# Cross-attention sums one step later, and three stages' weight preparation moved into earlier stages

## What was changed

1. Cross attention: the value sums of a pair are issued one step later (two steps behind the scores), VectorE's normalisation moves ahead of the copy of the sums, and the output projections move to later slots.
2. FP4: the weights are loaded in the stage before, the first two tiles of x are quantised in the weight block, 12 units of keys and values stay beside the weights instead of 15, and each tile's transposes are issued earlier.
3. Integer weights are loaded, quantised, transposed and kept during the mixture's early shared tiles (in the second expert's buffer, whose own load then waits), and the maximum of x is taken tile by tile in local attention.
4. Ternary weights are loaded, summed and clipped in the integer gate-and-up block, and transposed in the two gating blocks.

```diff
@@ cross attention, walk
+                    if slot in (6, 9):
+                        fill(b - 1, "o", slot // 9)
+                    elif slot == 11:
                         fill(b - 1, "n", 0)
-            for g in range(ALL_PAIRS + 1):
+            for g in range(ALL_PAIRS + 2):
...
-                if g >= 1:
-                    weigh(g - 1)
+                if g >= 2:
+                    weigh(g - 2)
@@ cross attention, VectorE: turn(g), weigh(g)
+                if g + 1 < ALL_PAIRS:
+                    normalise(g + 1)
             def weigh(g):
                 b, p = divmod(g, PAIRS)
-                if g + 1 < ALL_PAIRS:
-                    normalise(g + 1)
@@ first stage, SyncE
+            core.fp4_weights.load(sp)
+            kv.load(sp, 2)
@@ FP4 weight block
-KV_WEIGHTS = 15
+KV_WEIGHTS = 12
-                for w, name in enumerate(("L0_ffn_w_gate", "L0_ffn_w_up")):
-                    sp.dma_start(nat[:, w, 0:FT - 1, :], ...).then_inc(w_in[w], 16)
...
+                for n in range(2):
+                    quant_x.find_max(dve, n, core.xn[:, n, :])
...
+                    quant_x.multiply(dve, n, xq[:, n, :])
-                make(0, 10)
+                make(0, 9)
                 turn(0, 4)
+                make(9, 10)
+                turn(4, 8)
                 make(10, 12)
-                turn(4, 8)
-                make(12, 15)
@@ FP4 tiles, TensorE
                 for t in range(TILES):
                     if t + 1 < TILES:
-                        turn_x(t + 1, (t + 1) % 2)
                         gate_up(t + 1, (t + 1) % 2)
                     make(t, "a")
                     turn_h(t, t % 2)
                     down(t, t % 2)
+                    if t + 2 < TILES:
+                        turn_x(t + 2, t % 2)
                     make(t, "c")
@@ mixture, SyncE
+            for w, name in enumerate(("L2_ffn_w_gate", "L2_ffn_w_up", "L2_ffn_w_down")):
+                sp.dma_start(int_w[w].rearrange("p (n k) -> p n k", k=ins[name].shape[1]), ...)
             weights(0, 0)
+            sp.wait_ge(next_ps, first_part[3])
             weights(1, 1)
@@ mixture, TensorE
+            def turn_int(w):
+                pe.wait_ge(int_ready, w + 1)
+                for g, (blocks, _) in enumerate(int_parts(w), first_part[w]):
+                    if g >= 2:
+                        pe.wait_ge(next_copied, g - 1)
+                    for j, src in enumerate(blocks):
+                        last = nc.tensor.transpose(next_banks[g % 2][:, j * P:(j + 1) * P], src, core.ident[:, :])
+                    last.then_inc(next_ps, 1)
...
+                if t in (5, 6, 7):
+                    turn_int(t - 5)
             pe.wait_ge(slots_ready, 1)
+            pe.wait_ge(next_copied, first_part[3])
@@ mixture, VectorE
-            for t in range(4, EARLY):
-                early(t)
+            int_max(0)
+            early(4, lambda: int_scale(0), lambda: divide_and_round(0))
+            int_multiply(0)
...
+            early(6, lambda: int_scale(2), lambda: divide_and_round(2))
+            int_multiply(2)
+            early(7)
+            early(8)
@@ local attention, VectorE finish(b)
+                for t in (2 * b, 2 * b + 1):
+                    dve.wait_ge(norm.done, t + 1)
+                    nc.vector.tensor_reduce(core.next_weights.x_max[:, t:t + 1], core.xn[:, t, :], AX.X, ALU.max, ...)
@@ integer feed-forward, first block
-                nc.vector.tensor_reduce(xmax[:, :], core.xn[:, :, :].rearrange("p t d -> p (t d)"), AX.X, ALU.max, ...)
+                nc.vector.tensor_reduce(xmax[:, :], core.next_weights.x_max[:, :], AX.X, ALU.max)
-                for w in range(3):
...
-            def _(pe):
-                transpose_weights(nc, pe, None, parts, ps, core.ident[:, :], ready, filled, copied)
@@ integer gate and up
+            def ternary(w):
+                act.wait_ge(clipped, w + 1)
+                nc.scalar.activation(tern[:, w, :], nat[:, w, :], ACT.Identity, bias=minus_magic[:, :])
...
+                if u in (13, 15, 17):
+                    ternary((u - 13) // 2)
...
+                if u in (5, 6, 7):
+                    bit_sum(u - 5)
+                if u == 9:
+                    bit_scale()
+                if 10 <= u <= 15:
+                    bit_clip((u - 10) // 2, u % 2)
@@ integer gating, both phases
+                    if t % 2 == 1:
+                        copy_next(t // 2)
...
+                for g, (blocks, _) in enumerate(parts):
+                    if g >= 2:
+                        pe.wait_ge(copied, g - 1)
+                    for j, src in enumerate(blocks):
+                        last = nc.tensor.matmul(next_ps[g % 2][:, j * P:(j + 1) * P], src, ident16[:, :],
+                                                start=True, stop=True)
+                    last.then_inc(filled, 1)
@@ ternary feed-forward, first block
-                for w in range(3):
-                    dve.wait_ge(w_in[w], 16)
-                    nc.vector.tensor_reduce(part[:, w:w + 1], nat[w][:, :], AX.X, ALU.add, ...)
...
-                transpose_weights(nc, pe, None, parts, ps, ident16[:, :], ready, filled, copied)
```

More of the change, by code:

```diff
@@ L229, in later @@
     return not isinstance(t, int) or t >= 2
[L232 to L245, removed]
 class Banks:
@@ L691, in multiply, with __init__, load @@
                                      ALU.mult).then_inc(self.ready, 1)
+class Fp4Weights:
+    def __init__(self, nc, ins, ctx):
+        self.ins = ins
+        self.ff = ins["L0_ffn_w_gate"].shape[0]
+        st = Stage(nc, ctx, "f4n")
+        self.nat = st.sb("nat", [P, 2, -(-self.ff // P), D])
+        self.down_in = st.sb("down_in", [P, 2, self.ff])
+        self.w_in = [st.sem(f"w_in{j}") for j in range(3)]
+    def load(self, sp):
+        rows, full = self.ff // P, self.ff // P * P
+        for w, name in enumerate(("L0_ffn_w_gate", "L0_ffn_w_up")):
+            sp.dma_start(self.nat[:, w, 0:rows, :], self.ins[name][0:full, :].rearrange("(r p) k -> p r k", p=P)
+                         ).then_inc(self.w_in[w], 16)
+            sp.dma_start(self.nat[0:self.ff - full, w, rows, :], self.ins[name][full:self.ff, :]
+                         ).then_inc(self.w_in[w], 16)
+        sp.dma_start(self.down_in[:, :, :], self.ins["L0_ffn_w_down"].rearrange("(r p) k -> p r k", p=P)
+                     ).then_inc(self.w_in[2], 16)
 def stage_fp4_ffn(nc, core, ins):
@@ L714, in stage_fp4_ffn @@
             kv_ps = [st.ps(f"kv_ps{j}", [P, 512]) for j in range(2)]
-            padded, w_in = st.sem("padded"), [st.sem(f"w_in{j}") for j in range(4)]
+            padded = st.sem("padded")
             filled, copied = st.sem("filled"), st.sem("copied")
@@ L865, in stage_fp4_ffn @@
                 for where in "abc":
-                    if unit < kv.ALL and where in ("ac" if t < 0 else "abc" if t % 2 else "ab"):
+                    if unit < kv.ALL and where in ("ac" if t < 0 else "abc" if t % 4 else "bc"):
                         units[t, where] = unit
@@ L1133, in walk @@
                     between(b, 2 * s)
-                if g >= 1:
+                if 1 <= g <= ALL_PAIRS:
                     turn(g - 1)
@@ L1377, in stage_moe @@
     ADDED = (2, 3, 3, 3, 2, 2, 1)
+    next_w = core.next_weights
+    BLOCK, WMAX = 32, 7.0
+    INT_FT = next_w.int_wdT.shape[1]
+    INT_N = INT_FT * D
+    NB = INT_N // BLOCK
     BUFS = 6
@@ L1416, in stage_moe @@
         y = st.sb("y", [P, D])
+        pieces = [w13[:, 1, 0, :, :].rearrange("p k f -> p (k f)"), w13[:, 1, 1, :, :].rearrange("p k f -> p (k f)"),
+                  w2[:, 1, :, :].rearrange("p k d -> p (k d)")]
+        int_w = [piece[:, 0:INT_N] for piece in pieces]
+        amax, ws, wr = (st.sb(n, [P, NB]) for n in ("amax", "ws", "wr"))
         ps_g, ps_u = ([st.ps(f"ps_{n}{c}", [P, 512]) for c in range(2)] for n in "gu")
@@ L1431, in stage_moe @@
         late_h = [st.sem(f"late_h{c}") for c in range(2)]
+        int_in, int_ready = [st.sem(f"int_in{w}") for w in range(3)], st.sem("int_ready")
+        next_ps, next_copied = st.sem("next_ps"), st.sem("next_copied")
         y_out, listed_out = st.sem("y_out"), st.sem("listed_out")
@@ L1434, in stage_moe, with int_parts @@
         block = ctx.enter_context(nc.Block())
+        def int_parts(w):
+            if w < 2:
+                return [([int_w[w][:, n * D + kt * P:n * D + (kt + 1) * P] for n in range(r0, r0 + 3)],
+                         next_w.int_wT[:, w, kt, r0 * P:(r0 + 3) * P])
+                        for kt in range(KD) for r0 in range(0, INT_FT, 3)]
+            ff = INT_FT * P
+            return [([int_w[2][:, n * ff + kt * P:n * ff + (kt + 1) * P] for n in range(2)],
+                     next_w.int_wdT[:, kt, :]) for kt in range(INT_FT)]
+        next_banks = (ps_l, ps_x)
+        sizes = [len(int_parts(w)) for w in range(3)]
+        first_part = [sum(sizes[:w]) for w in range(4)]
         def bound(eng, e):
@@ L1629, in store_y, with copy_next @@
```

(127 more changed lines are left out.)

182 lines of the change are left out of this document (62 added, 120 removed).

## The program it belongs to

```python
def fp4_quant_dequant(x):                     # L0 feed-forward, blocks of 16, x and weights
    scale = jnp.maximum(jnp.max(jnp.abs(xb), axis=-1, keepdims=True) / 6.0, 1e-12)
    idx = jnp.searchsorted(_MID, jnp.abs(xb / scale))
    return (_GRID[idx] * jnp.sign(xb / scale) * scale).reshape(shape)
...
sim = jnp.einsum('bihd,bjhd->bhij', q, k) * scale        # L1 cross attention, 16 heads of 64
attn = jax.nn.softmax(jnp.where(mask, sim, neg), axis=-1)
out = jnp.einsum('bhij,bjhd->bihd', attn, v)
...
top_v, top_i = jax.lax.top_k(probs, K)                   # L1 mixture, 8 experts, top 2, plus shared experts
...
def lpbq_dequant(w):                          # L2 integer feed-forward, 4-bit weights, blocks of 32
    s = jnp.maximum(jnp.max(jnp.abs(wb), axis=-1, keepdims=True) / qmax, 1e-12)
    return (jnp.clip(jnp.round(wb / s), -qmax - 1.0, qmax) * s).reshape(O, I)
x = act_qdq(x)                                # one scale over the whole tensor, also for up, gate, products
...
def _weight_quant(w):                         # L3 ternary feed-forward
    scale = 1.0 / jnp.clip(jnp.mean(jnp.abs(w)), 1e-05)
    return jnp.clip(jnp.round(w * scale), -1.0, 1.0) / scale
x = x + jnp.tanh(g_xattn[0]) * _L0_xattn_ref(_layernorm(x), ctx_1024, ctx_1024)
x = x + jnp.tanh(g_ffn[0])   * _L0_ffn_ref(_layernorm(x), ...)    # FP4
x = x + jnp.tanh(g_xattn[1]) * _L1_xattn_ref(...)                 # cross attention
x = x + jnp.tanh(g_ffn[1])   * _L1_ffn_ref(...)                   # mixture
x = x + jnp.tanh(g_xattn[2]) * _L2_xattn_ref(...)                 # local attention
x = x + jnp.tanh(g_ffn[2])   * _L2_ffn_ref(...)                   # integer
x = x + jnp.tanh(g_xattn[3]) * _L3_xattn_ref(...)                 # scan
x = x + jnp.tanh(g_ffn[3])   * _L3_ffn_ref(...)                   # ternary
```

## Baseline

| what | before |
|---|---|
| median of three executions | 2323.43 us |
| the profiled execution | 2327.65 us, span 2325.9 us, mean granted clock 0.919 |
| busy share of the span | TensorE 81%, VectorE 56%, ScalarE 36%, GpSimd 11% |
| FP4 weight block, about 59 to 107 us | TensorE 39.08 of 55 us busy in 59:114 |
| FP4 tiles | about 114 to 362 us |
| cross attention | about 362 to 742 us |
| mixture | about 742 to 1375 us |
| local attention | about 1375 to 1555 us |
| integer feed-forward | weight block from 1556.29, first tile at 1589.96, gate and up to 1681, gating to 1764 |
| ternary feed-forward | weight block from 2182.42, first tile at 2222.94, end 2325.9 |

### Its profile

One profiled execution on the slowest core, in us unless ns is written; L12 is line 12 of the kernel. 1 busy time (PEld: TensorE's weight loads), 2 busy tenths in 40 slices (PEclk: granted clock), 3 DMA queues, 4 the chain that ended last, 5 costly groups with the idle time before them and its releaser, 6 DMA issues. The chain is left out here.

```text
span 2325.9 us, 39670 instructions
## 1 busy us (share of the span) xinstructions
PE 1885.9 (81%) x13712; PEld 1522.1 (65%) x13713; DVE 1304.5 (56%) x4699; ACT 827.7 (36%) x2239; POOL 265.5 (11%) x435
## 2 busy tenths in 40 slices
PE   8789997888887959999999978967806869999255
PEld 6456665666655959999999866854505757777123
DVE  7667665666775311111111244775486369999756
ACT  3323334545543101111111016843475224444155
POOL 2001112000000050000000443310001300000210
PEclk9899999999999979999999988988957979999589
DMA  3301111110001620231220102110000311111101
GB/s 127 115 36 46 46 50 62 53 57 37 37 37 34 243 75 16 77 133 57 101 79 23 54 26 94 54 43 0 0 0 0 96 43 41 33 44 22 54 1 36
DMA packets 104573, 126.99 MB, mean 55 GB/s; under 512 B 31840, under 2 KB 83560, under 8 KB 102632
## 3 DMA queue, kind: packets, MB, share of 16 engines
q1 hardware_dynamic: 93272, 109.35, 14.0%
q0 software_dynamic: 3072, 8.39, 1.1%
q10 hardware_dynamic: 8080, 7.35, 1.0%
HBM read 86.39 MB, written 34.54 MB: 52 GB/s over the span
## 5 line engine op out<-in xcount | busy, mean ns | idle before, releaser
L1655 DVE TENSOR_TENSOR me_h<-me_sg,me_ps_u 128x512 f32<-128x512 f32 x106 | 72.5, 686 | 311.1 <-PE me_ps_u L1497 273.6
L1618 ACT ACTIVATE me_sg<-me_ps_g 128x512 f32<-128x512 f32 x106 | 63.3, 597 | 411.4 <-PE me_ps_g L1497 354.0
L1258 ACT ACTIVATE ca_e<-ca_scored,ca_neg_max 128x256 f32<-128x256 f32 x256 | 127.2, 499 | 139.0 <-DVE ca_neg_max L1317 139.0
L1497 PE MATMUL me_ps_g<-me_x_turned,me_w 128*128 128x128 f32 x1184 | 144.5, 275 | 0.5 <-ACT me_x_turned L1622 0.5
L1497 PE MATMUL me_ps_u<-me_x_turned,me_w 128*128 128x128 f32 x1184 | 144.3, 275 | 0.0
L1497 PEld LDWEIGHTS me_ps_g<-me_x_turned,me_w 128*128 128x128 f32 x1184 | 140.7, 192 | 3.1 <-issue 1.4
L1504 PE MATMUL me_ps_y<-me_w,me_h 128*128 128x256 f32 x592 | 140.0, 379 | 0.0
L1497 PEld LDWEIGHTS me_ps_u<-me_x_turned,me_w 128*128 128x128 f32 x1184 | 138.2, 192 | 0.0
L1317 DVE CUSTOM_DVE_ANT_0 ca_scored<-ca_main,ca_mask_add 128x256 f32<-128x256 f32 x256 | 93.2, 420 | 45.2 <-PE ca_main L1198 45.2
L2769 ACT ACTIVATE sc_y_all<-ss_v 128x16 f32<-128x16 f32 x256 | 60.9, 238 | 159.1 <-DVE ss_v L2832 159.0
L1504 PEld LDWEIGHTS me_ps_y<-me_w,me_h 128*128 128x128 f32 x592 | 106.8, 190 | 11.4
(11 more groups left out here) (434 smaller groups left out, 4425.5 us busy)
## 6 DMA issues: line engine op xcount, KB each, us to landing
me_w<-in_L_ffn_w_e SPq DMA_DIRECT2D x24, 1024.0 KB, 8.9
ss_gb<-scan_g_band SPq DMA_DIRECT2D x15, 512.0 KB, 3.7
ca_k_list<-kv_out SPq DMA_DIRECT2D x28, 256.0 KB, 2.4
ca_v_list<-kv_out SPq DMA_DIRECT2D x28, 256.0 KB, 2.4
moe_x_list<-me_zeros SPq DMA_DIRECT2D x1, 5248.0 KB, 21.4
me_x_tile<-moe_x_list SPq DMA_DIRECT2D x38, 128.0 KB
moe_y_list<-me_y ACTq DMA_DIRECT2D x37, 128.0 KB, 1.7
ca_kT<-ca_k_list SPq DMA_DIRECT2D x4, 1024.0 KB, 5.0
```

The source lines that it names most:

```text
L1258: nc.scalar.activation(e[:, g % 3, e_, it, :], scored[:, g % 2, e_, it, :], ACT.Exp, scale=-1.0, bias=neg_max[:, g % 2, n:n + 1], accum_ou ...
L1497: last = nc.tensor.matmul(ps[:, j * P:(j + 1) * P], w[:, n, kt, f:f + P], x[:, kt, :], start=(kt == 0), stop=(kt == KD - 1))
L1618: nc.scalar.activation(sg[:, c, :], ps_g[c][:, :], ACT.Silu).then_inc(done, 1)
L1655: nc.vector.tensor_tensor(h[:, c, :, :].rearrange("p j n -> p (j n)"), sg[:, c, :], ps_u[c][:, :], ALU.mult).then_inc(done[c], 1)
```

## Timing with the edit

The kernel now needs 5.7% less time.

The changed kernel takes 2191.98 us (median; 2188.34 to 2195.85) where the kernel before took 2324.63 us beside it (2321.08 to 2330.48): a ratio of 0.9427, 95% interval 0.9413 to 0.9441, or 133 us less.

What follows compares the result with a forecast made beforehand. Stages run one after another, so gains add, with TensorE setting cross attention's pace: -48 - 30 + 12 - 26 + 5 + 1 - 20 = -106, or 2217 us, shaded to 2222, range 2188 to 2262.

Steps and rivals of the forecast that it cites:

- the mixture: Mixture stage: 36 transposes come onto a busy TensorE, 9.4 us, and some waits between two banks; +12 us.
- Cross attention: Cross attention: TensorE sets the pace and idles 62 us ahead of the value sums, waiting for transposes' copies; 48 us gone.
- Ternary weights: Ternary block loses its sums, clips and transposes, the 26.8 us in which TensorE waited for the ternary weights; 26 us gone.
- Integer weights: Integer weight block of 33.7 us: a small maximum, its reduction and a block's end remain, about 4 us; 30 us gone.
- The way to the other side: Unrolled code and transfers in the mixture starve engines for instructions, and cross attention turns VectorE-bound; about 2335 us, slower 0.02.
- Its other half: Second part of the way to the other side: cross attention turns VectorE-bound with no gain.
- FP4: FP4 stage: weights' wait of 7.49 us and about 10 more go, three moved units +6, earlier transposes about 9 back; -20 us.
- Gate and up, and gating: Integer gate-and-up and gating blocks: the ternary weights' work adds to nearly full engines; +5 us.
- Local attention: Local attention: the per-tile maxima cost +1 us.
- The 5 us taken off for caution: Whole kernel: 2217 us shaded to 2222, since gains in tightly coupled pipelines rarely come whole.

## Afterwards

### Why the prediction was right, and which terms were mis-sized

The prediction was a gain that adds up stage by stage, 106 us by its terms, shaded to 2222 us. The measured 2192 us lie inside its range of 2188 to 2262, close to the low end; the gain was 133 us. The way it comes about, stage by stage, was right, but the forecast is 30 us too slow, and most of that is one term, the mixture, which had the wrong sign: with the others as they were measured and the mixture as predicted, the time would have been some 21 us longer. That this error and most of the smaller ones stayed inside the range, 4 us from its end, is in part luck. The main cause of the outcome is the order in cross attention: with that order alone put back, the kernel took 2244.93 us, so it is worth 53 of the 133 us. The rest is spread over the other moves, by the traces (whose spans differ by 138 us) 33.5 us ahead of the ternary tiles, 24.6 us around the integer weights, 23.4 us in the FP4 stage and its neighbours, and 8.7 us in the mixture, less 4.9 us in local attention. Of these, only 7 of the 33.5 us and the causes in the mixture were isolated by runs.

- Cross attention, predicted 48 of the 62 us in which TensorE waited for copies ahead of the value sums: right in mechanism, measured 52. Those waits went to zero, and 13.3 us came back as waits of the transposes for normalised values. TensorE is busy for 313 us in a stretch of 328 now; it is the bound, as predicted, and VectorE with 254 us is not.
- Ternary weights, predicted 26 us from TensorE's wait for them: measured 33.5. The 7 us that were missed are GpSimd's. The old block had a reduction over partitions in it, and the first tile then waited for GpSimd's next operation (6.73 us of "issue" in the chain of waits). With one unused reduction of 0.43 us put back into the changed kernel, it took 2201.23 us, 9 us more, of which 7 lie in this stage; the pauses were 7.04 us ahead of the reduction and 7.60 us behind it. The prediction read that block's TensorE and not its GpSimd. The Trainium skill, GPSIMD Engine Reference, section Instruction dispatch, says that the first call to a freshly loaded kernel of GpSimd pays about 6 us with no instruction to show for it. The pauses here are 7.0 to 7.6 us; whether a load of code fills them no run shows.
- Integer weights, predicted 30 us with 4 us left: measured 24.6 us. The trace points to the same pause: with the block all but empty, its one reduction over partitions started 7.65 us behind GpSimd's last operation, and the first tile came 7.4 us behind the maximum, not 4. In the old block such a pause (8.79 us) lay under VectorE's arithmetic. The rest, 1.7 us, is the end of local attention, 14.8 us from its last exponential to this block before and 16.5 us now, with the maxima in it. Neither was isolated.
- The mixture, predicted 12 us slower: measured 8.7 us faster (9.7 less 1.0). This was the worst term, 21 us off, and it failed in what it took for granted: the price of the transposes was right (the same transposes alone, on the kernel before, cost 9 us), but the standstill beside them, while GpSimd issues the 32 scatters that sort the tokens (TensorE idle for 26 us in a stretch of 60), has no term in the sum. It all but goes when these issues are not back to back. With VectorE's integer work alone added to the kernel before, the kernel took 2310.06 us and was 12 us faster (ratio 0.9948); with eight memsets of 0.86 us between GpSimd's issues and nothing else, it took 2306.89 us and was 15 us faster (ratio 0.9936). Both leave 6.5 to 7 us of the 26. In the standstill TensorE waited for a product of VectorE, which started 18.4 us behind its last input, and that for an operation of ScalarE, 7.8 us behind its input. What held these two up while the issues ran is not shown.
- The way to the other side that the prediction named was this same standstill with the wrong sign: more work and transfers in the mixture starving the engines of instructions for longer. The work it feared was what eased it, and that instructions were lacking is not shown: VectorE and TensorE went on 10 us ahead of the next packet of the instruction queues. Its other half, cross attention bound by VectorE, did not come either (254 of 328 us busy).
- FP4, predicted 20 us: measured 23.4 (9.0 up to the first tile, 14.4 from there to cross attention's first exponential). The split was off. The load's wait did go, but VectorE then had to wait 2.78 us for ScalarE, and the quantisation of the two tiles of x stands ahead of the first tile as it did, so the block gave 9 and not 17.5 us; in the tiles the waits for the transposed x (13.1 us before) are gone, and TensorE's granted clock over them is 0.99 where it was 0.96, so three units more fit into less time. Which part each piece of this has was not isolated.
- Gate and up, and gating, predicted 5 us for the work put into them: measured 0. TensorE was busy for 87.6 of 89 us in gate and up before and after, while VectorE rose from 45.8 to 59.1 us; there was room.
- Local attention, predicted 1 us for the maxima: measured 4.9. VectorE has 4.3 us more to do there and TensorE's granted clock is 0.94 where it was 0.97; which of the two costs the time stays open.
- The 5 us taken off for caution, since gains in coupled pipelines rarely come whole, were not needed: with cross attention's order put back, the kernel took 53 us more, where that stage alone had gained 52.

### What to carry to other kernels

Moving a consumer one pipeline step later is worth most of the idle time that its engine shows ahead of it (here 52 of 62 us), as long as the engine that feeds it has spare time: read it as the group's "idle before". When a block is emptied, look at every engine in it, GpSimd above all: pauses of 7 us around its reduction over partitions were hidden only under other work. And where a profile calls a gap "issue", look in the program for what the instruction waits for, and in the other engines' timelines for what ended just ahead of it: here TensorE's gap of 23.5 us was a wait for VectorE, and VectorE was late while GpSimd issued a steady row of scatters. Slowing that row down made the kernel faster.

### What the runs showed of the hardware

- While GpSimd issued a row of 32 indirect transfers, one every 1.27 us, at 105 GB/s, an operation of ScalarE started 7.8 us behind its input and one of VectorE 18.4 us behind its last input, and TensorE, which waited for that one, stood still for 23.5 us in one piece. With a memset of 0.86 us behind every fourth issue, TensorE's idle time in 805:865 fell from 25.6 to 6.5 us. That pauses between the issues cure it is measured; why the engines were late is not shown. The instruction queues had no packet from 825 to 862 in the kernel before, but the engines went on at 852, and with the pauses there was none in 827:853 while TensorE was busy for 19.7 of 26 us. The Trainium skill, Runtime: NRT & Kernel Launch, section Instruction fetch mechanics, says that each sequencer fetches blocks of 256 instructions through a queue of its own, and that the cost of going from one block to the next is mostly hidden. The single packets of 0.02 MB in the instruction queue fit such blocks; whether a fetch was late here no run shows.
- After the standstill TensorE ran at its lower level, 1.2 GHz (granted clock 0.50 in 852:857): 16 products of 128x128 took 2.81 us from 856.42 and 1.95 us from 862.69. The granted clock of 805:865 was 0.77 against 0.97 with the pauses.
- A GpSimd issue of an indirect transfer takes 0.96 us (the first of a row 1.30), and up to 2.59 us beside VectorE operations on 128x1536 fp32 from and to SBUF in the changed kernel.
- A reduction over partitions on GpSimd shows 0.36 to 0.45 us, with 7.0 to 8.8 us of pause ahead of it after ordinary operations, and 7.6 us behind it before a TENSOR_TENSOR. It is not so behind every reduction: in the changed kernel a cast of 128x128 came 2.8 and 2.1 us behind one (those of 1576.67 and 1622.47).
